# First attention: scores in two row groups of 64 rows, two sequences to a pair of banks

## The chip, the cores and the metric

The kernel runs on one core of a Trainium2 chip. A core has TensorE (PE: matmuls, with weight loads shown apart as PEld), VectorE (DVE), ScalarE (ACT), GpSimd (POOL) and SyncE (SP), each with its own in-order queue of instructions; they wait for each other by semaphores. Matmuls write to PSUM, eight banks of 128 partitions x 512 float32. The metric is the time of one execution on the device in microseconds (us).

## The reference

Two post-norm decoder layers on x of 64 sequences x 64 tokens x 128. What the change touches is the first step, causal self-attention with 16 heads of 8:

```
x = LN(x + attention(x, W_attn, b_attn, W_proj, b_proj))   # 16 heads of 8, causal, S = 64
x = LN(x + experts gated by ctx_512 and tokens)            # 8 experts, all computed
x = LN(x + top-2 of 8 experts)                             # routed
x = LN(x + cumulative mean(x))
x = LN(x + attention over ctx_512)
x = LN(x + top-2 of 8 experts, 4 x 128 wide)               # routed

q, k, v = split(x @ W_attn + b_attn)         # heads of 8
att = softmax(where(causal, q @ k.T / sqrt(8), -inf))
y = (att @ v) @ W_proj + b_proj
```

## The kernel before

The 64 sequences are cut into 8 groups (`GROUPS`) of 8 sequences (`SEQS`), 512 tokens each. Every piece of work is a step such as `("att_scores", g, b)`: group g, sequence b. A step has a part on each engine that `WORK` names for it. Which step comes next on an engine is set by a written-out order: `MERGED` is a string of signs, each a track (`attention()`, `dense()`, `blocks()` and others) and an engine; `merged_work` turns it into one list, and each engine runs its own steps of that list in order. The tracks run interleaved: while PE does first attention of later groups it also does the gated experts of earlier ones (`up`, `down`: L1224 to L1226 and L1242). The routed experts (`s_up` L1266, `s_down` L1287), with POOL's indirect DMAs (`scatter` L681, `gather` L696) around them, fill the second half.

Attention of one sequence goes as follows. `att_keys` (DVE, L888) writes two sequences' masked keys: `k_x` holds the 64 keys 8 times, once for each pair of heads (`PAIRS`), with zeros in the 112 rows that don't belong to that pair. `q_m` holds the queries twice, for even and for odd heads, so 128 columns. `att_scores` on PE (L1175) multiplies them: all 128 rows are contracted, out come 128 x 512 scores of one sequence (parity x query, pair x key). A second matmul (L1178) adds the causal mask from `causal`, in bfloat16. DVE takes the row maximum (L916) and subtracts it (L919), ACT takes the exponential (L771). `att_turn` transposes on PE (L1183), ACT copies to `probsT` (L775), which has 3 slots. `att_values` (L1195) multiplies two sequences' probabilities in four column groups of 32 and also their sums; ACT and DVE form the inverse and `att_heads` (L930 to L935) scales. `att_out` (L1204) projects.

These steps, and the transposes, the routers and others, share four PSUM banks named `light` (`LIGHT = 4`). `LIGHT_USES` says how many a step takes, `given_back` which engine's part of a step frees them. `take(u)` on PE waits until the bank's last user is done (`light_done`). `Order.place_banks` picks the banks from the merged list.

A float32 matmul shows as two records (two passes) in the trace, so 64 score matmuls are 128 records of L1175.

## Time and profile before

| | us |
|---|---|
| median of 3 runs (864.83 to 870.96) | 866.86 |
| the profiled execution | 867.52 |
| its span, first to last instruction | 865.7 |
| PE busy | 731.2 |
| DVE busy | 538.5 |
| ACT busy | 475.7 |
| POOL busy | 387.7 |
| PE, L1175 (scores), 128 records | 72.4 |
| DVE, L888 (masked keys), 32 instructions | 40.1 |

The profile's time stands beside the median as 867.52 to 866.86; 1.8 us of it lie outside the span. Busy times of one engine are the union of its instructions; a matmul's record runs past the start of the next one, so the pace of matmuls is read from start to start. An engine's share of the span says nothing about a stretch; the table by stretch and the chain of waits do.

### The profile page before, as it was taken

How to read it: one execution, taken by the hardware profiler on the slowest of the kernel's cores; microseconds unless marked ns; L12 is line 12 of the kernel's file. 1: busy time of each engine (PE TensorE's matmuls, PEld its weight loads, DVE VectorE, ACT ScalarE, POOL GpSimd, SP SyncE). 2: the span in 40 equal slices, each digit the busy share in tenths (PEclk: the TensorE clock that was granted, in tenths of full speed). 3: DMA queues.
4: the chain of work that ended last, by engine and by line, in shares of the span. 5: the costliest groups of instructions: out<-in, count | busy, mean ns of one | idle time of the engine just before them, and what ended most of it. 6: DMA issues, size and time to landing. Idle time of an engine off the chain costs nothing.

```text
span 865.7 us, 18385 instructions
## 1 busy us (share of the span) xinstructions
PE 731.2 (84%) x5898; PEld 608.5 (70%) x5936; DVE 538.5 (62%) x2028; ACT 475.7 (55%) x1215; POOL 387.7 (45%) x425
## 2 busy tenths in 40 slices
PE   5869989989999999987789979799987898858830
PEld 2446867868688688974578868688977788858730
DVE  3767687777788867576888788664521566504304
ACT  2535446454553755464478745668754687636611
POOL 4706007033065840427793165744076643554233
PEclk9989999999999999999999989879999899989975
DMA  9900000000003203046335412558788766767721
GB/s 298 270 2 14 1 14 1 14 2 13 1 2 89 64 20 87 1 138 175 93 88 150 125 50 83 177 138 251 197 250 255 191 184 171 217 187 217 197 72 52
DMA packets 135662, 98.45 MB, mean 114 GB/s; under 512 B 24080, under 2 KB 119312, under 8 KB 135312
## 3 DMA queue, kind: packets, MB, share of 16 engines
q1 hardware_dynamic: 126656, 77.58, 32.4%
q0 software_dynamic: 8192, 16.79, 6.3%
q10 hardware_dynamic: 720, 2.90, 0.9%
q8 instruction: 50, 0.82, 0.4%
q14 instruction: 44, 0.36, 0.1%
HBM read 70.03 MB, written 27.20 MB: 112 GB/s over the span
## 4 chain that ended last, share of the span: by engine, by line
PE 36%; POOL 19%; issue 15%; DVE 11%; DMA 9%; ACT 4%; SPq 4%; another core or an unknown queue 1%; POOLq 0%; ACTq 0%; DVEq 0%
PE mix L1242 9%; POOL rows_back L696 9%; POOL rows_sorted L681 8%; PE light L1175 4%; PE hid L1266 3%; DMA rows_back<-rows_done,slot 3%; PE hid L1224 2%; PE hid L1225 2%; PE hid L1226 2%; PE mix L1287 2%; PE light L1195 2%; DMA staged<-in_w_in 2%; ACT x_all L797 2%; PE light L1183 2%; PE light L1204 1%
## 5 line engine op out<-in xcount | busy, mean ns | idle before, releaser
L681 POOL DMA_INDIRECT rows_sorted<-x_all,slot x128 | 127.5, 996 | 100.6 <-DVE slot L1051 63.2
L696 POOL DMA_INDIRECT rows_back<-rows_done,slot x128 | 122.1, 954 | 101.9 <-issue 48.8
L828 ACT ACTIVATE hidden_s<-hid,staged 128x128 f32<-128x128 f32 x425 | 120.5, 367 | 80.9 <-PE hid L1266 80.5
L1266 PE MATMUL hid<-rowsT,staged 128*128 128x128 f32 x850 | 121.4, 289 | 21.6 <-DMA staged<-in_w_in 15.1
L1266 PEld LDWEIGHTS hid<-rowsT,staged 128*128 128x128 f32 x850 | 108.9, 201 | 31.7 <-issue 19.4
L1242 PEld LDWEIGHTS mix<-late 128*128 128x128 f32 x1024 | 122.5, 192 | 7.7 <-issue 3.8
L1242 PE MATMUL mix<-late 128*128 128x128 f32 x1024 | 124.7, 276 | 0.2
L1002 DVE TENSOR_TENSOR rows_y<-mix,staged_b 128x128 f32<-128x128 f32 (+2 forms) x107 | 39.3, 369 | 116.7 <-PE mix L1287 115.4
L814 ACT ACTIVATE late<-hid 128x512 f32<-128x512 f32 x128 | 73.5, 595 | 61.7 <-PE hid L1226 58.0
L1287 PE MATMUL mix<-late,hidden_s 128*128 x680 | 92.1, 279 | 4.8 <-ACT hidden_s L828 4.0
L666 POOL TENSOR_SCALAR picked<-gate_src 128x256 f32<-128x256 f32 x64 | 56.9, 889 | 85.1 <-DVE gate L908 82.4
L1287 PEld LDWEIGHTS mix<-late,hidden_s 128*128 128x128 f32 x680 | 83.9, 194 | 8.4 <-issue 8.2
L984 DVE SCALAR_TENSOR_TENSOR z<-mix,gate,z 128x128 f32<-128x128 f32 x224 | 63.0, 344 | 42.4 <-PE mix L1242 41.8
L1175 PE MATMUL light<-k_x,q_m 128*128 128x512 f32 x128 | 72.4, 648 | 8.9 <-issue 4.0
L771 ACT ACTIVATE shifted<-shifted 128x512 f32<-128x512 f32 x64 | 40.2, 628 | 67.3 <-DVE shifted L919 67.1
L1224 PE MATMUL hid<-x_lo,w_hi 128*128 128x512 f32 x128 | 59.6, 466 | 0.3 <-issue 0.2
L916 DVE TENSOR_REDUCE row_max<-light 128x8 f32<-128x512 f32 x64 | 43.9, 687 | 24.9 <-remote 17.1
L797 ACT ACTIVATE x_all<-z,shift,rstd 128x128 f32<-128x128 f32 x128 | 52.5, 485 | 11.1 <-DVE shift L966 11.1
L669 POOL TENSOR_TENSOR picked<-picked,gate_src 128x256 f32<-128x256 f32 x64 | 51.8, 810 | 5.3
L775 ACT ACTIVATE probsT<-light 128x512 f32<-128x512 f32 x64 | 37.5, 585 | 27.9 <-PE light L1183 27.9
L1225 PE MATMUL hid<-x_hi,w_hi 128*128 128x512 f32 x128 | 51.5, 403 | 0.0
L1226 PE MATMUL hid<-x_hi,w_lo 128*128 128x512 f32 x128 | 51.5, 402 | 0.0
(144 smaller groups left out, 1281.1 us busy)
## 6 DMA issues: line engine op xcount, KB each, us to landing
staged<-in_w_in SPq DMA_DIRECT2D x85, 258.0 KB
staged_b<-in_b_out SPq DMA_DIRECT2D x170, 64.0 KB
rows<-rows_sorted SPq DMA_DIRECT2D x38, 256.0 KB
rows_done<-rows_y SPq DMA_DIRECT2D x38, 256.0 KB, 3.3
staged<-in_w_in SPq DMA_DIRECT2D x85, 64.5 KB
rows_sorted<-rows SPq DMA_DIRECT2D x2, 1984.0 KB, 13.0
x_all<-in_x SPq DMA_DIRECT2D x8, 256.0 KB, 6.9
rows_sorted<-x_all,slot POOLq DMA_INDIRECT x128
```

The source lines that it names most:

```text
L681: pool.indirect_dma_start(out=rows_sorted[p], out_offset=bass.IndirectOffsetOnAxis(slot[p, st][:, TILES * k + i, c:c + 1], 0), in_=x_all[: ...
L696: pool.indirect_dma_start(out=rows_back[n % 2][:, c, i], out_offset=None, in_=rows_done[p], in_offset=bass.IndirectOffsetOnAxis(slot[p, st ...
L797: ins = act.activation(x_all[:, g, i], z_of(g, step[2])[:, i], ACT.Identity, bias=shift[k][:, i:i + 1], scale=rstd[k][:, i:i + 1])
L814: act.activation(hidden[:, len(hidden_of) % 2, c], hid[:, n % 2], ACT.Relu).then_inc(hid_done[n % 2], 1)
L828: ins = act.activation(hidden_s[st][:, k % 2, j * P:(j + 1) * P], hid[:, n % 2, j * P:(j + 1) * P], ACT.Relu, bias=staged[st][:, r, place[ ...
L1175: pe.matmul(bank, q_m[:, b].rearrange("p a q -> p (a q)"), k_x[:, b // 2 % 2, b % 2].rearrange("p a k -> p (a k)"), start=True, stop=False ...
L1224: pe.matmul(hid[:, n % 2], w_hi[:, e, cols], x_lo[g % 2][:], start=True, stop=False)
L1225: pe.matmul(hid[:, n % 2], w_hi[:, e, cols], x_hi[g % 2][:], start=False, stop=False)
L1226: pe.matmul(hid[:, n % 2], w_lo[:, e, cols], x_hi[g % 2][:], start=False, stop=True).then_inc(hid_full[n % 2], 1)
L1242: ins = pe.matmul(mix[:, m % 2, i * D:(i + 1) * D], hidden[:, k % 2, c, i * P:(i + 1) * P], w_out[2][:, e, c], start=(c == 0), stop=(c == ...
L1266: ins = pe.matmul(hid[:, n % 2, c * P:(c + 1) * P], weights, rowsT[st][:, c if st == 3 else unit % 4], start=True, stop=True)
L1287: ins = pe.matmul(mix[:, m % 2, i * D:(i + 1) * D], hidden_s[st][:, k % 2, (i + c) * P:(i + c + 1) * P], flat[:, bass.ds(e * (CHUNKS[st] * ...
```

## The change

The heads are split into two halves by rows: rows 0 to 63 hold head pairs 0 to 3, rows 64 to 127 pairs 4 to 7. A score matmul now contracts 64 rows only. For two sequences j = 0, 1 and two halves h = 0, 1 there are four matmuls of 64 rows x 256 columns; half h writes to its own bank, sequence j to that bank's half j. So two sequences fill a pair of banks, each bank with four head pairs of both. `k_x` needs only `PAIRS // 2` copies of the keys (`pair_mask` has 4 columns), half the columns. The causal mask is now added first (it starts the bank), before PE waits for the queries and keys. `att_scores` becomes a step of PE alone, one for two sequences, that takes two `light` banks; the DVE and ACT part becomes `att_shift`, one for each bank, and DVE's gives the bank back. `att_values` reads its tiles from both slots. The semaphore `scores_read` goes; `light_full` serves for it. DVE waits for the turn two back before each row maximum. `MERGED` is written anew for all tracks.

```diff
-ATT_PACK = [("ident", P, P), ("parity", P, 2), ("pair_mask", P, PAIRS), ...
+ATT_PACK = [("ident", P, P), ("parity", P, 2), ("pair_mask", P, PAIRS // 2), ...
...
-            out.append(("att_scores", g, b))
+            if b % 2 == 0:
+                out.append(("att_scores", g, b // 2))
+            out.append(("att_shift", g, b))
...
 MERGED = (
-    "AABDABCABABACEDCCCAACCBBAABBACBACBBACBAABBACDBABCDABBCDBAACDABDACBBAABBBACACCABBBBAACACBBACACACBBBCBCAACHGCC",
+    "AABDABABBCAACEDCCCACCBBAABBABCCBBACBABABBDACBDCABBCDBAACDDABBBACABBBACACCABBBBAACCBBACACABBBCCBCAACHGCHCGAAC",
...
-    k_x = sb("k_x", [P, 2, 2, PAIRS, S])
+    k_x = sb("k_x", [P, 2, 2, PAIRS // 2, S])
...
                 elif kind == "att_q":
                     full(u)
                     if g:
-                        act.wait_ge(scores_read, SEQS * g)
+                        full(order.light["att_scores", g - 1, SEQS // 2 - 1] + 1)
...
-                    if SEQS * g + 2 * n > 2:
-                        dve.wait_ge(scores_read, SEQS * g + 2 * n - 2)
-                    dve.tensor_tensor(k_x[:, n % 2], kT[:, 2 * n:2 * n + 2].unsqueeze(2).to_broadcast([P, 2, PAIRS, S]),
-                                      pair_mask.unsqueeze(1).unsqueeze(3).to_broadcast([P, 2, PAIRS, S]),
+                    if SEQS // 2 * g + n >= 2:
+                        full(order.light[("att_scores", *divmod(SEQS // 2 * g + n - 2, SEQS // 2))] + 1)
+                    dve.tensor_tensor(k_x[:, n % 2], kT[:, 2 * n:2 * n + 2].unsqueeze(2).to_broadcast([P, 2, PAIRS // 2, S]),
+                                      pair_mask.unsqueeze(1).unsqueeze(3).to_broadcast([P, 2, PAIRS // 2, S]),
                                       ALU.mult).then_inc(k_x_done, 1)
...
-                elif kind == "att_scores":
+                elif kind == "att_shift":
                     r = step[2] % 2
                     n = order.count_before("D", step)
+                    u = order.light["att_scores", g, step[2] // 2] + r
+                    if n >= 2:
+                        full(order.light[("att_turn", *divmod(n - 2, SEQS))])
...
                 elif kind == "att_scores":
-                    bank = take(u)
+                    halves = [take(u), take(u + 1)]
+                    for bank in halves:
+                        pe.matmul(bank, identb, causal, start=True, stop=False)
                     if b == 0:
                         read_out(("att_q", g))
-                    if b % 2 == 0:
-                        pe.wait_ge(k_x_done, order.count("D", ("att_keys", g, b // 2)))
-                    pe.matmul(bank, q_m[:, b].rearrange("p a q -> p (a q)"),
-                              k_x[:, b // 2 % 2, b % 2].rearrange("p a k -> p (a k)"), start=True,
-                              stop=False).then_inc(scores_read, 1)
-                    pe.matmul(bank, identb, causal, start=False, stop=True).then_inc(light_full[bank_of[u]], 1)
+                    pe.wait_ge(k_x_done, order.count("D", ("att_keys", g, b)))
+                    for j in range(2):
+                        for h, bank in enumerate(halves):
+                            heads = slice(S * h, S * h + S)
+                            ins = pe.matmul(bank[:, j * G // 2:(j + 1) * G // 2],
+                                            q_m[heads, 2 * b + j].rearrange("p a q -> p (a q)"),
+                                            k_x[heads, b % 2, j].rearrange("p a k -> p (a k)"), start=False, stop=(j == 1))
+                            if j == 1:
+                                ins.then_inc(light_full[bank_of[u + h]], 1)
...
+                    for h in range(2):
+                        read_out(("att_turn", g, 2 * b + h))
                     for j in range(2):
                         n = 2 * b + j
-                        read_out(("att_turn", g, n))
...
-                                                probsT[:, (SEQS * g + n) % SLOTS, i], start=True, stop=True)
+                                                probsT[:, (SEQS * g + 2 * b + i // 2) % SLOTS, 2 * j + i % 2],
+                                                start=True, stop=True)
```

On PE at the program's start, from the values' projection of group 0 (L1141; the matmul operands are listed after the arrow). Before:

```order
L1141 MATMUL light<-att_pack,xT_in 64x128 x16
L1175 MATMUL light<-k_x,q_m 128x512
L1178 MATMUL light<-mask_pack 128x512
L1175 MATMUL light<-k_x,q_m 128x512
L1178 MATMUL light<-mask_pack 128x512
L1183 MATMUL light<-att_pack,shifted 128x128 x4
```

and after the change:

```order
L1148 MATMUL light<-att_pack,xT_in 64x128 x16
L1179 MATMUL light<-mask_pack 128x512 x2
L1186 MATMUL light<-k_x,q_m 128x256 x4
L1195 MATMUL light<-att_pack,shifted 128x128 x4
L1179 MATMUL light<-mask_pack 128x512 x2
```

Two masks and four half-width matmuls of 64 rows stand where two sequences' matmuls and masks alternated; the next pair's scores follow after one turn.

On PE in the interleaved stretch, group 1, around `att_values` of its sequences 2 and 3. Before:

```order
L1175 MATMUL light<-k_x,q_m 128x512
L1178 MATMUL light<-mask_pack 128x512
L1183 MATMUL light<-att_pack,shifted 128x128 x4
L1195 MATMUL light<-probsT,att_pack 32x128 x4
L1195 MATMUL light<-probsT,v_x 32x128 x4
L1195 MATMUL light<-probsT,att_pack 32x128 x4
L1195 MATMUL light<-probsT,v_x 32x128 x4
L1175 MATMUL light<-k_x,q_m 128x512
L1178 MATMUL light<-mask_pack 128x512
L1131 MATMUL light<-xT_in,att_pack 128x512
L1183 MATMUL light<-att_pack,shifted 128x128 x4
L1242 MATMUL mix<-late 128x128 x8
```

and after the change:

```order
L1195 MATMUL light<-att_pack,shifted 128x128 x4
L1256 MATMUL mix<-late 128x128 x8
L1208 MATMUL light<-probsT,att_pack 32x128 x4
L1208 MATMUL light<-probsT,v_x 32x128 x4
L1208 MATMUL light<-probsT,att_pack 32x128 x4
L1208 MATMUL light<-probsT,v_x 32x128 x4
L1179 MATMUL light<-mask_pack 128x512 x2
L1186 MATMUL light<-k_x,q_m 128x256 x4
L1138 MATMUL light<-xT_in,att_pack 128x512
```

The scores of sequence 5 stood ahead of the turn and those of 6 behind the values; now the pair 6 and 7 stands behind the values, and a `down` (L1256) stands between turn and values.

On DVE at the program's start, with the semaphores that each waits for. Before:

```order
L888 TENSOR_TENSOR k_x<-kT,att_pack 128x1024 [waits scores_read]
L916 TENSOR_REDUCE row_max<-light 128x8 [waits light_full3]
L919 TENSOR_TENSOR shifted<-light,row_max 128x512 [waits exp_done,dve_step]
L916 TENSOR_REDUCE row_max<-light 128x8 [waits light_full2]
L919 TENSOR_TENSOR shifted<-light,row_max 128x512 [waits exp_done,dve_step]
```

and after the change:

```order
L892 TENSOR_TENSOR k_x<-kT,att_pack 128x512 [waits light_full3]
L923 TENSOR_REDUCE row_max<-light 128x8 [waits light_full2,light_full3]
L926 TENSOR_TENSOR shifted<-light,row_max 128x512 [waits exp_done,dve_step]
L923 TENSOR_REDUCE row_max<-light 128x8 [waits light_full3,light_full0]
L926 TENSOR_TENSOR shifted<-light,row_max 128x512 [waits exp_done,dve_step]
```

The order is the same, the masked keys have half the columns, and each row maximum waits for a second bank, that of the turn two back.

## Rows read from the trace of the kernel before

**Rows 1.** The page: PE's busy time, its tenths in 40 slices, its granted clock
```profile
PE 731.2 (84%) x5898; PEld 608.5 (70%) x5936; DVE 538.5 (62%) x2028; ACT 475.7 (55%) x1215; POOL 387.7 (45%) x425
PE   5869989989999999987789979799987898858830
...
PEclk9989999999999999999999989879999899989975
```

**Rows 2.** L1175 by stretch: length, PE busy (records), loads, clock, DMA share, GB/s
```profile
0.00:60.00 60.00, 13.89 (x22) 3.92 (x22) 0.92 0.69 205
60.00:340.00 280.00, 44.78 (x82) 12.93 (x82) 0.99 0.08 21
340.00:480.00 140.00, 13.71 (x24) 3.85 (x24) 0.99 0.41 111
```

**Rows 3.** By stretch: length, busy PE, PEld, DVE, ACT, POOL, then clock, DMA
```profile
0.00:60.00 60.00, 39.82 (x280) 22.94 (x286) 33.60 (x56) 23.66 (x46) 26.21 (x36) 0.92 0.69 205
60.00:340.00 280.00, 267.18 (x2236) 211.30 (x2259) 211.87 (x621) 145.21 (x302) 101.23 (x115) 0.99 0.08 21
340.00:480.00 140.00, 122.69 (x1048) 99.58 (x1055) 103.76 (x372) 84.39 (x205) 77.12 (x84) 0.99 0.41 111
```

**Rows 4.** PE's waits from 60 to 340 us: total, times, longest
```profile
PE light L1212 <- DVE headsT L935: 5.0, 3, 1.9
...
PE light L1175 <- DVE shifted L919: 0.9, 4, 0.3
PE light L1183 <- ACT shifted L771: 0.8, 1, 0.8
PE light L1195 <- DVE shifted L919: 0.7, 2, 0.4
```

**Rows 5.** The chain of waits from 60 to 340 us, by line
```profile
by line: PE mix L1242 25.4%; PE light L1175 9.4%; PE hid L1224 7.2%; PE hid L1225 6.4%; PE hid L1226 6.3%; PE light L1195 5.8%; PE light L1183 4.2%; PE light L1141 3.4%; PE light L1204 3.2%; PE light L1131 2.9%; issue 2.9%; DVE z L984 2.4%;
```

**Rows 6.** The chain of waits from 14 to 60 us, by line
```profile
by line: another core or an unknown queue 16.6%; issue 12.7%; DVE row_max L916 12.1%; DVE k_x L888 11.1%; DVE shifted L919 9.3%; PE light L1175 8.6%; DVE inv_err L932 5.1%; DVE v_x L895 3.8%; DVE inv_err L930 3.2%; PE light L1204 2.7%; PE l
```

**Rows 7.** The chain of waits from 340 to 480 us, by line
```profile
by line: issue 30.0%; POOL rows_sorted L681 17.5%; POOL rows_back L696 10.1%; POOL picked L666 4.8%; POOL picked L669 4.2%; PE mix L1287 2.7%; PE mix L1242 2.7%; PE hid L1266 2.6%; DMA rows_back<-rows_done,slot 1.9%; DVE gate L908 1.6%; PE 
```

**Rows 8.** The chain in order of time: start, us, what
```profile
93.19 0.86 PE light L1175 x2
94.05 0.22 PE light L1178
...
94.49 0.23 PE hid L1225
```

**Rows 9.** Timeline of PE and its loads near 164 us: start, us, instructions
```profile
163.52 0.39 PE L1226 MATMUL hid<-x_hi,w_lo 128*128 128x512 f32 x1
...
163.84 0.43 PE L1195 MATMUL light<-probsT,att_pack 128*32 128x128 f32 x8
...
164.09 0.40 PE L1195 MATMUL light<-probsT,v_x 128*32 128x128 f32 x8
...
164.52 0.40 PE L1195 MATMUL light<-probsT,v_x 128*32 128x128 f32 x8
...
164.85 0.30 PEld L1175 LDWEIGHTS light<-k_x,q_m 128*128 128x128 f32 x2 [0.20 <-issue]
164.85 1.13 PE L1175 MATMUL light<-k_x,q_m 128*128 128x512 f32 x2
```

**Rows 10.** The loads of L1175: ns least, median, most; first and last start
```profile
L1175 PEld LDWEIGHTS light<-k_x,q_m x128: 186/190/338, 18.6 to 459.2; 128*128 128x128 f32 x128
```

**Rows 11.** DVE groups by line and form: busy us, mean ns, idle before
```profile
L919 DVE TENSOR_TENSOR shifted<-light,row_max 128x512 f32<-128x512 f32 x64 | 44.3, 692 | 2.2
L916 DVE TENSOR_REDUCE row_max<-light 128x8 f32<-128x512 f32 x64 | 43.9, 687 | 24.9 <-remote 17.1 <-PE light L1178 7.1
...
L932 DVE SCALAR_TENSOR_TENSOR inv_err<-inv_err,inv_sum 128x256 f32<-128x256 f32 x32 | 15.3, 478 | 1.1
L888 DVE TENSOR_TENSOR k_x<-kT,att_pack 128x1024 f32<-128x1024 f32 x32 | 40.1, 1255 | 5.4 <-ACT kT L747 5.4
```

71 lines of the change are left out of this document (36 added, 35 removed), and 1 row of the table WORK.

## The prediction

> **What bounds the kernel now.** I read the page first. TensorE (PE) is busy 84% of the span, and its row of tenths stands at 8 or 9 in most slices before slice 17, with the clock at full speed [rows 1]. The table by stretch makes this sharper: I cut the span where the kind of work changes. First attention has all its score matmuls before 480 us, and of the 128 records (two for a float32 matmul, so 64 sequences) 22 lie before 60 us, 82 in 60 to 340 and 24 in 340 to 480 [rows 2]. In 60 to 340 PE is busy 267.18 of 280 us, 95%, while VectorE (DVE) is at 211.87 and ScalarE at 145.21 [rows 3]. PE's waits there are small and scattered; the largest, on the layer norm's transpose, is 5.0 us in three pieces [rows 4]. The chain of waits says the same: in that stretch its shares are nearly all PE lines, the scores' L1175 with 9.4% of it [rows 5]. So a microsecond of PE work taken out of 60 to 340 is nearly a microsecond of time, if nothing else is late next.
>
> Before 60 us it is otherwise. PE is busy 39.82 of 60 us [rows 3], and the chain there is DVE's: row maximum 12.1%, key masking L888 11.1%, subtraction 9.3%, L1175 only 8.6% [rows 6]. From 340 to 480 the chain is mostly POOL (scatters and gathers, and their "issue" gaps), though PE is still busy 122.69 of 140 us [rows 3, 7]. After 480 us nothing that the change edits runs.
>
> **The scores on PE.** Today one sequence costs 0.86 us of back-to-back PE time in L1175 (two passes of 512 columns, 0.43 each) and 0.22 in the causal mask L1178 [rows 8], so a pair costs 2 x 1.08 = 2.16 us. The change keeps two masks of 512 columns for a pair (0.44) and puts four matmuls of 64 rows x 256 columns in place of two of 128 x 512. A pass of 256 columns is half of 0.43, about 0.215. Four matmuls are eight passes: 1.72 us if they follow each other, 0.86 if the lower and the upper 64 rows work at the same time.
>
> No row of this trace shows two row groups at once. The nearest shows column groups at once: L1195 sends eight passes of 128 columns to four column groups, and such a set follows the last after 0.215 us (164.09, and 164.52 two sets later) [rows 9]. One pass of 128 columns is a quarter of 0.43, 0.107 us; eight in a row would be 0.86 us, so the four groups overlap fully, even though every float32 matmul has two passes. I take full overlap for row groups too, 0.86 us a pair, since each group has its own rows, its own weights and its own bank; the other end is 1.72.
>
> A change of the array's shape costs something: L1226 starts at 163.52 [rows 9] and would be followed after 0.23, as its like L1225 is [rows 8], but L1195 starts at 163.84; L1195's last eight start at 164.52 and would be done feeding at 164.74, but L1175 starts at 164.85 [rows 9]. That is 0.1 us at each of the two changes, and a pair of the new form has two (into 64 rows and out again): 0.20 us. So a pair is 0.44 + 0.86 + 0.20 = 1.50 us in place of 2.16, a gain of 0.66; over 32 pairs 21 us of PE time. With the groups one after another it is 2.36, a loss of 0.20 a pair.
>
> The weights are the second limit to look at. Two loads of L1175 take 0.30 us together [rows 9] and 0.19 each [rows 10], so the second starts 0.11 behind the first; a pair now has eight loads, 0.88 us at that pace, level with the 0.86 of its columns. I therefore add nothing. The Trainium skill speaks against hoping for less (TensorE: Matmul & The Clock Gate, LDWEIGHTS): a load's time goes by its columns, and half the rows don't shorten it. By that page of the Trainium skill (Why this matters for your kernels) four row tiles measured 3.07 times and not 4 times the speed; scaled to two, an estimate of 1.53 times, a pair's columns would take 1.12 us, the gain would be 0.40, and the time about 5 us above my forecast. No run shown here has such a row.
>
> **By stretch.** In 60 to 340 there are 82 / 2 = 41 sequences, 20.5 pairs: 20.5 x 0.66 = 13.5 us of PE work less. With PE 95% busy I take 13.
>
> **Key masking on DVE.** L888 takes 1.26 us on average for 1024 columns. The nearest rows for 512 are L919 with 0.692 (which reads PSUM) and, downwards, L932 with 0.478 for 256 [rows 11]; I take 0.69, the higher, so 0.57 less each, 18 us of DVE in all. That is worth time only where DVE leads the chain: L888's 11.1% of the 46 us in 14 to 60 is 5.1 us, and 45% of it (0.57 of 1.26) is 2.3. L1175's part there gains nothing, because the first row maximum now waits for both banks of a pair (0.44 + 0.86 + 0.10 = 1.4) and not for one sequence (1.08). I take 2 us. The ends are 4, and a loss of 2: 0.3 us of latency at each of the six pairs takes L888's part back, and a wait for the second bank comes on top.
>
> **340 to 480.** 24 records are 6 pairs, 4.0 us of PE work. POOL's DMA instructions hold the chain for a good part of this stretch [rows 7]; their start hangs on routing and so on PE before, but their own pace doesn't change. I take 1 us; ends 0 and 4.
>
> **What is added.** PE must have both banks before the first mask of a pair: one instruction waits for two light_done semaphores, and behind it on PE's in-order queue stand the turns, `up` and `down` of the same engine. Four light banks serve all of it. In a pair the two banks come free at different times, and the second is often the bank of the last `att_shift`, 1.4 us of DVE later (L916 and L919, 0.69 each [rows 11]). In 60 to 340 the places stand about 13 us apart (280 / 20.5) and feed-forward matmuls lie between, so most are covered; the waits on the light path that PE shows today in that stretch and that belong to scores, turns and values are all small, the largest three 0.9, 0.8 and 0.7 us [rows 4]. I charge 3 us more, ends 0 and 20. `att_values` now waits for both copies of a pair at its start; a later turn stands between already, so nothing. DVE's new wait before each row maximum, for the turn two back, is an old one made explicit (the subtraction waited for the exponential of the same turn); nothing. `k_x` may be refilled when a pair two back is done, as before. The rest of the program is ordered anew by the table: POOL takes `gather` of group 0 ahead of part 1's scatters, for example. I can't price that and give it 0, plus or minus 4.
>
> **Sum.** 13 + 2 + 1 - 3 + 0 = 13 us. The profiled execution took 867.52 (span 865.70 and 1.8 around it), so 854.5; it lies 0.7 above the median of 866.86. Against the median that is 853.9; I say 854.
>
> **Rivals.**
> (a) *The row groups don't overlap*, so the change doesn't do what it says. A pair costs 2.36: 20.5 x 0.20 = 4 us more in the middle, 1 after, 2 back from DVE and 3 for banks: 867 + 6 = 873. With half an overlap eight passes take 1.29, the gain is 0.23 a pair, and 20.5 x 0.23 + 2 + 0.5 - 3 = 4 us are left: 863. For it: no row shows two row groups. Against it: column groups overlap fully with the same two passes. The figure for four tiles that the Trainium skill gives in TensorE: Matmul & The Clock Gate is a case between half and full, at about 859.
> (b) *Banks: the pair waits.* PE stands before the masks until DVE has read the other bank. It decides from 0.66 us of new wait per pair, where the gain is gone. If PE waits one whole `att_shift` (0.69 + 0.69 = 1.38) at each pair, the middle loses 20.5 x (1.38 - 0.66) = 15 us, the rest balances: 882; at 1.0 us a pair 867 + 7 = 874, slower. For it: four banks, and a pair takes half of them. Against: 13 us between pairs, and DVE idle a quarter of that stretch.
> (c) *All of it arrives.* DVE's 18 us also loosen 60 to 340, the bank waits don't come, and 340 to 480 gives its 4: 13.5 + 4 + 4 = 21.5, so 845.
> (d) *Given back later.* The first 340 us are 14 shorter, but POOL and the weight transfers after 480 wait on other things: 862 to 866.
>
> **How the numbers follow.** Forecast as summed, 846 to 861: 0.55. (c) 0.12. (a) 0.05 with no overlap and 0.06 with part of it. (b) 0.11. (d) 0.11. About 1% (8.7 us) is what a measurement of this kernel tells from no change. Faster by more needs less than 858.2: the forecast's case nine times in ten and all of (c), with a little of the partial (a): 0.64. Slower by more than 1%, above 875.5, comes from (b) mostly, and a bit of (a): 0.10. The rest, 0.26, is within 1%. The range leaves out half of (c)'s far end and the far ends of (a) and (b): 842 to 870.
>
> **What the profile after would show.** If right: the 64-row line's records of the upper and lower group start within some 10 ns of each other, the pair's eight passes span about 0.86 us, PE's busy time falls by 15 to 25 us, and `up` of group 5 stands some 13 us earlier. L888's successor takes 0.65 to 0.70. If (a): the records of a pair follow each other over 1.7 us. If (b): the list of PE's waits has the mask's line on the subtraction with tens of microseconds. If (d): the stretch from the first `s_up` of stage 6 to the end is longer than before by what was gained. I would be wrong above all if the overlap of column groups doesn't carry over to row groups, or if two banks at once is dearer than it looks.

## The result, and the profile after

The changed kernel takes 875.29 us, median of 16 runs (868.65 to 878.61); the kernel before, run beside it, 867.37 (860.35 to 872.83). The ratio is 1.0085, with a 95% interval of 1.0058 to 1.0113. A second comparison on another chip gave 1.0061 [1.0033, 1.009] (r5_changed, below). So it is 0.6 to 0.9% slower, clear of the noise. The prediction was 854, range 842 to 870. The time lies outside it, on the other side of no change.

The page of the changed kernel's profile, its busy times, PE's tenths and its granted clock:

```profile
PE 725.4 (83%) x6064; PEld 612.0 (70%) x6064; DVE 521.5 (60%) x2028; ACT 478.4 (55%) x1215; POOL 378.1 (43%) x425
...
PE   4768989999898999996799969899996889868630
...
PEclk9789999999999999996799988999998899979875
```

PE's busy time fell by 5.8 us only (731.2 before [rows 1]) where I expected 15 to 25, but a busy time is the union of records that run past each other, and it grows where the clock is low: the mean granted clock of this execution is 0.923, before 0.943. The clock row has a 7 in its second slice and a 6 and a 7 in slices 19 and 20, where [rows 1] has 9s.

The table by stretch (length, busy PE, PEld, DVE, ACT, POOL with their records, then clock, DMA share, GB/s):

```profile
0.00:60.00 60.00, 38.26 (x290) 22.47 (x291) 26.56 (x48) 23.26 (x45) 24.25 (x36) 0.86 0.69 205
60.00:340.00 280.00, 261.60 (x2383) 214.22 (x2382) 203.71 (x612) 149.09 (x312) 95.08 (x114) 0.98 0.10 27
340.00:480.00 140.00, 124.65 (x983) 100.85 (x982) 103.77 (x407) 80.30 (x189) 76.19 (x85) 0.90 0.31 87
```

Against [rows 3]: in 60 to 340 PE is busy 5.6 us less and DVE 8.2, the clock is 0.98 in place of 0.99. In 0 to 60 the clock fell from 0.92 to 0.86, in 340 to 480 from 0.99 to 0.90.

One pair in the chain in order of time (start, us, what), near 94 us; [rows 8] is the same place before:

```profile
94.10 0.43 PE light L1179 x2
94.53 1.06 PE light L1186 x8
95.60 0.48 PE light L1195 x3
```

And in the timeline of PE (the second row is all eight passes of a pair; [rows 9] answers to it):

```profile
93.94 0.59 PE L1179 MATMUL light<-mask_pack 128*128 128x512 bf16 x2
94.47 1.13 PE L1186 MATMUL light<-k_x,q_m 64*128 64x256 f32 x8
95.53 0.44 PE L1195 MATMUL light<-att_pack,shifted 128*128 128x128 f32 x2
```

So the row groups work side by side. A stretch of 0.03 us at 94.47 holds two of the eight passes (0.49 us), and the pair's scores take 1.06 us with their change of shape, where one sequence alone took 0.86. Chain pieces give 0.43 + 1.06 = 1.49 us for a pair, predicted 1.50; from the first mask's start to the turn's start it is 95.53 - 93.94 = 1.59. Either way it was 2.16 before.

The groups of the masks and scores (busy us, mean ns, idle before), and of DVE's row maximum; then who waits for L1186, and the keys' line:

```profile
L1186 PE MATMUL light<-k_x,q_m 64*128 64x256 f32 x256 | 40.0, 435 | 3.9 <-ACT q_m L758 2.7 <-DVE k_x L892 1.2
...
L1179 PE MATMUL light<-mask_pack 128*128 128x512 bf16 x64 | 20.3, 401 | 7.2 <-ACT probsT L779 5.4 <-DVE x_lo L978 1.5 <-DVE z L953 0.3
```

```profile
L923 DVE TENSOR_REDUCE row_max<-light 128x8 f32<-128x512 f32 x64 | 43.9, 687 | 39.6 <-PE light L1186 39.0
```

```profile
L1186 PE MATMUL light<-k_x,q_m x256: 376/376/793, 18.8 to 473.0; 64*128 64x256 f32 x128
...
  DVE row_max L923: 39.0, 22
```

```profile
L892 DVE TENSOR_TENSOR k_x<-kT,att_pack x32: 674/683/1361, 18.0 to 457.5; 128x512 f32<-128x512 f32 x32
```

L1186's busy time is 40.0 us where L1175 had 72.4. The masked keys take 0.683 us, predicted 0.69. What is new is the idle time ahead of the row maximum, 39.6 us where [rows 11] has 24.9. Nearly all of it (39.0) ends with L1186, so DVE's new wait for the turn two back is hardly ever the last.

PE's waits from 60 to 340 us, then from 385 to 435 us (total, times, longest):

```profile
PE light L1156 <- DVE ctx_tok L905: 6.4, 2, 3.5
PE light L1218 <- DVE headsT L942: 1.9, 1, 1.9
...
PE light L1179 <- ACT probsT L779: 1.8, 1, 1.8
PE light L1195 <- DVE shifted L926: 1.6, 2, 1.0
```

```profile
PE light L1171 <- ACT ctxT L763: 3.3, 1, 3.3
PE light L1350 <- ACT probs L849: 2.7, 1, 2.7
PE light L1195 <- ACT shifted L775: 2.5, 1, 2.5
PE light L1179 <- ACT probsT L779: 2.2, 1, 2.2
```

The second list belongs to this stretch (the table by stretch again, of the changed kernel and then of the kernel before):

```profile
385.00:435.00 50.00, 35.39 (x273) 24.76 (x272) 32.80 (x126) 22.71 (x51) 36.24 (x37) 0.73 0.25 72
```

```profile
385.00:435.00 50.00, 37.65 (x303) 27.20 (x306) 36.30 (x105) 23.55 (x57) 37.90 (x38) 0.97 0.51 142
```

PE is busy 35.4 of 50 us, at a clock of 0.73, where it was 37.7 at 0.97. Where the time went is read from the start of each group's first `up` (L1224 before, L1238 after): group 0 at 71.5 us before and 75 after, group 5 at 339 and 341, group 6 at 425 and 435, group 7 at 516 and 523, the end at 866 and 870. So 3.5 us are lost at the start; the middle, from group 0's to group 5's, takes 266 us where it took 268, but with routed work ahead of time in it (the first `s_up` at 317 us, before at 329); and from 341 to 435 it takes 94 us where it took 86. In that last stretch PE runs the serial steps of attention for groups 6 and 7 and of group 0's second layer, since the feed-forward and routed work that stood between them before has been done already. What follows 435 gets 5 us back.

### The profile page after: what moved, and what is told of

Its sections match the earlier page's. It is cut to its first block, busy times and chain, and to the rows that moved or that the text cites. A ratio compares the mean times of both kernels' runs of the same rounds, so it can differ in the third digit from the quotient of the medians.

```text
span 870.4 us, 18743 instructions
## 1 busy us (share of the span) xinstructions
PE 725.4 (83%) x6064; PEld 612.0 (70%) x6064; DVE 521.5 (60%) x2028; ACT 478.4 (55%) x1215; POOL 378.1 (43%) x425
## 4 chain that ended last, share of the span: by engine, by line
PE 57%; DVE 14%; issue 7%; POOL 7%; DMA 6%; ACT 5%; SPq 3%; POOLq 0%; DVEq 0%; ACTq 0%
PE mix L1256 12%; PE hid L1280 6%; POOL rows_back L700 6%; PE mix L1301 5%; PE hid L1238 4%; PE light L1186 4%; PE hid L1239 3%; PE hid L1240 3%; PE light L1195 3%; PE light L1208 3%; DMA rows_back<-rows_done,slot 2%; ACT x_all L801 2%; PE light L1179 1%; PE light L1226 1%; DVE stats L957 1%
## 5 line engine op out<-in xcount | busy, mean ns | idle before, releaser
L685 POOL DMA_INDIRECT rows_sorted<-x_all,slot x128 | 125.0, 977 | 116.6 <-DVE slot L1058 79.1
L1256 PEld LDWEIGHTS mix<-late 128*128 128x128 f32 x1024 | 122.1, 192 | 6.9 <-issue 3.9
L1256 PE MATMUL mix<-late 128*128 128x128 f32 x1024 | 125.5, 277 | 0.0
L923 DVE TENSOR_REDUCE row_max<-light 128x8 f32<-128x512 f32 x64 | 43.9, 687 | 39.6 <-PE light L1186 39.0
L1238 PE MATMUL hid<-x_lo,w_hi 128*128 128x512 f32 x128 | 59.2, 462 | 1.9 <-issue 1.8
L1195 PE MATMUL light<-att_pack,shifted 128*128 128x128 f32 x256 | 44.4, 307 | 12.4 <-ACT shifted L775 7.3
L673 POOL TENSOR_TENSOR picked<-picked,gate_src 128x256 f32<-128x256 f32 x64 | 47.4, 741 | 5.3
```

The costliest lines, as they stand in the source:

```text
L685: pool.indirect_dma_start(out=rows_sorted[p], out_offset=bass.IndirectOffsetOnAxis(slot[p, st][:, TILES * k + i, c:c + 1], 0), in_=x_all[: ...
L1195: ins = pe.transpose(bank[:, i * P:(i + 1) * P], probs[:, b % 2, i * P:(i + 1) * P], ident)
L1238: pe.matmul(hid[:, n % 2], w_hi[:, e, cols], x_lo[g % 2][:], start=True, stop=False)
L1256: ins = pe.matmul(mix[:, m % 2, i * D:(i + 1) * D], hidden[:, k % 2, c, i * P:(i + 1) * P], w_out[2][:, e, c], start=(c == 0), stop=(c == ...
```

## The experiments

Ratios are to the kernel before on the same chip, with 95% intervals. In what follows "halved" means 256 columns in place of 512; "pair" means two sequences' scores in a row on PE; the two tables are `MERGED` of before and of after.

**r1_before_order.** After's instructions in before's table: the odd sequences' score steps are taken out of PE's row, so that each pair stands where its even sequence stood.

```diff
-    MERGED = (the table of after)
+    MERGED = (the table of before, without PE's steps ("att_scores", g, odd))
```

> The changed kernel with the order of the kernel before: its table with the odd sequences' score steps of PE dropped, everything else in the old order. Theory 1, the new table gives the gain back: about 0.985 of before (854), as forecast. Theory 2, the pair itself costs (two banks at once, PE and DVE taking turns in the first 75 us): about as the changed kernel, 1.00 to 1.01. Theory 3, PE's work in first attention isn't on what sets the end: within 0.5% of before, whatever the order.

1.0262 [1.0213, 1.0311], 890.36 us. PE's waits from 60 to 340 us, in that run:

```profile
PE light L1179 <- DVE shifted L926: 9.5, 6, 3.1
PE light L1132 <- DVE shifted L926: 3.8, 4, 1.3
PE light L1195 <- DVE shifted L926: 3.1, 5, 0.9
```

It is slower than every theory said. The new table does not give the gain back, it saves 15 us. The pair of banks costs: the mask that opens a pair waits 9.5 us for DVE to read a bank, in six pieces. That is my rival (b), in the old table; in the changed kernel's list above the mask's line never waits for the subtraction L926.

**r1_pool_order.** After's table, but POOL's steps stand in before's order (group 0's `gather` behind part 1's scatters again).

```diff
-    MERGED = (after; on POOL: gather of group 0 ahead of part 1's scatters)
+    MERGED = (after; POOL's steps in the order of before)
```

> The changed kernel with POOL's steps alone in the order of before (scatters of part 1 ahead of the gather of group 0, and the two other exchanged places). If the 12 us by which those scatters start later (385 to 398 us) are what was lost: 8 to 12 us faster than the changed kernel, 0.995 to 1.0 of before. If they only reflect starvation that comes anyway: as the changed kernel, 1.0085.

1.0579 [1.0523, 1.0635], 919.31 us. Neither expectation came. PE waits 41.6 us in 340 to 480, 29.2 of them in one wait of a turn for ACT, and the mean clock of the execution falls to 0.906. POOL's old places don't fit the rest of the new table; what its new places cost or give by themselves, this run doesn't show.

**r1_half_both.** Before's kernel and table, single banks, scores and keys halved; the other half of each bank holds only the mask, so half of the head pairs have no scores. The mask comes first in the bank, and the waits of keys and queries go by `light_full`, as in the changed kernel.

```diff
-                    pe.matmul(bank, q_m[:, b]..., k_x[:, b // 2 % 2, b % 2]..., start=True, stop=False)
-                    pe.matmul(bank, identb, causal, start=False, stop=True)
+                    pe.matmul(bank, identb, causal, start=True, stop=False)
+                    pe.matmul(bank[:, 0:G // 2], q_m[:, b]..., k_x[:, b // 2 % 2, b % 2, 0:PAIRS // 2]..., start=False, stop=True)
...
-                    dve.tensor_tensor(k_x[:, n % 2], ...
+                    dve.tensor_tensor(k_x[:, n % 2, :, 0:PAIRS // 2], ...
```

> The kernel before, its order and its single banks, with half the columns in each score matmul (256 of 512 get scores, the others hold the mask alone) and half the columns of masked keys. So it leaves out the scores of head pairs 4 to 7. PE has 0.43 x 64 = 27 us less, DVE 18 us less, nothing else changes. Theories 1 and 2: 0.975 to 0.98 of before. Theory 3: 0.995 to 1.0.

0.9757 [0.9705, 0.9809], 846.84 us: 21 us less. The same sums that I used for the change would say 0.86 x 20.5 = 17.6, and 2, and 1, so 21 us. The total agrees, but not term by term: in its trace (an execution of 853.08 us, 6 above the median) group 0's first `up` comes 5 us earlier, where I had 2, and the middle is 12 us shorter, where I had 17.6. That the total is met is partly luck.

**r1_full_rows.** The changed kernel with `heads = slice(0, P)` in place of 64 rows: its four matmuls a pair contract 128 rows and follow each other, so the scores hold other heads' products.

```diff
-                            heads = slice(S * h, S * h + S)
+                            heads = slice(0, P)
```

> The changed kernel with all 128 rows contracted in its four matmuls of a pair, so that they can't overlap (each sums over both halves of the heads, so the scores are others). PE gets 0.86 - 0.30 = 0.56 us a pair more, 18 us in all. If PE's work sets the time: 12 to 18 us slower than the changed kernel, 1.022 to 1.03 of before. Theory 3: within 4 us of the changed kernel, 1.008 to 1.013.

1.0178 [1.0133, 1.0224], 883.23 us. In its chain a pair's eight passes are one piece:

```profile
91.81 1.73 PE light L1186 x8
```

1.73 us in place of 1.06, so the row groups save 0.67 a pair, 21 us of PE's time in all. They are worth 8 us (1.0178 to 1.0085). One reason is visible: with the longer matmuls the clock is 1.00 from 0 to 60 (0.86 in the changed kernel), and group 0's first `up` starts at 72 us and not 75. So the row groups gain about 11 us behind that point and lose 3 ahead of it. The time lies between the two expectations.

**r2_half_scores.** As r1_half_both, but DVE writes all keys.

```diff
-                              k_x[:, b // 2 % 2, b % 2].rearrange(...), start=True, ...
+                              k_x[:, b // 2 % 2, b % 2, 0:PAIRS // 2].rearrange(...), start=False, ...
```

> As r1_half_both, but with all columns of the masked keys on DVE: only PE's 27 us are taken out. It leaves out the scores of head pairs 4 to 7. If PE's work is nearly all of the 21 us that r1_half_both won: 0.98. If DVE's 18 us had half of it: 0.987.

0.9908 [0.9871, 0.9946], 856.46 us. 27 us of PE work are worth 8 us by themselves; with DVE's 18 us taken as well (r1_half_both) it is 21. That is less than either expectation for PE. Neither engine's work is on the path alone.

**r2_pair_half.** The changed kernel and its table, but each bank gets one 128-row matmul of 256 columns for its own sequence: a pair costs PE what two sequences cost in r1_half_both, and there is no change of shape. Half of the head pairs have no scores.

```diff
-                    for j in range(2):
-                        for h, bank in enumerate(halves):
-                            ... 64 rows x 256 columns, four in all
+                    for h, bank in enumerate(halves):
+                        pe.matmul(bank[:, 0:G // 2], q_m[:, 2 * b + h]..., k_x[:, b % 2, h]..., start=False, stop=True)
```

> The changed kernel, its table and its pairs of banks, but with one matmul of 128 rows x 256 columns in each bank: no change of the array's shape, and the same PE work per pair as r1_half_both (0.43 for masks, 0.86 for scores, 1.29 us in place of 1.59). It leaves out the upper four head pairs of the first and the lower four of the second sequence. It splits the 28 us between the changed kernel and r1_half_both. If the shape changes and loads are what costs (0.3 us x 32 = 10 us of PE): 0.99 or better. If pairs of banks, with the order that they ask for, cost: 5 us or less off the changed kernel, 1.00 to 1.01.

0.9938 [0.9912, 0.9963], 860.68 us. PE's and DVE's instructions on the scores are those of r1_half_both, at 0.9757. The difference, 0.0181 or 16 us, is what the pair and its table cost; I had charged 3 and 0. What is left to the changed kernel, 1.0085 - 0.9938, is 13 us for 0.25 us more a pair (1.49, here 0.38 + 0.86 in the chain). The ratio falls between the two expectations: both things cost. One thing beside PE's time differs. Here a sequence's bank is full after its own matmul; in the changed kernel both banks are written to until the last of the eight passes. Where DVE is ready, the first row maximum of a pair starts 0.70 us after the pair's first score matmul here and 1.23 there, and DVE's idle time ahead of its row maxima is 23.1 us here, 39.6 there and 44.4 in r1_full_rows:

```profile
L923 DVE TENSOR_REDUCE row_max<-light 128x8 f32<-128x512 f32 x64 | 43.9, 685 | 23.1 <-PE light L1184 22.4
```

```profile
L923 DVE TENSOR_REDUCE row_max<-light 128x8 f32<-128x512 f32 x64 | 43.9, 686 | 44.4 <-PE light L1186 44.2
```

**r2_fillers.** The changed kernel with mask matmuls that nobody reads ahead of 14 of PE's waits (2 to 12 of them, 89 in all), to keep PE busy before 75 us and between 385 and 435 us.

```diff
+FILL = {("att_turn", 0, 0): 8, ("att_turn", 0, 2): 4, ..., ("x_turn", 0): 10}
...
+                for _ in range(FILL.get(step, 0)):
+                    pe.matmul(bank, identb, causal, start=True, stop=True)
```

> The changed kernel with 2 to 12 mask matmuls of 512 columns more in front of 14 waits of PE (before 70 us and in 385 to 430 us), each into the bank that the step has just taken and overwrites: work that fills waits and keeps PE busy. If the low clock of these two stretches (17 and 27 us at half speed) costs: 4 to 10 us faster than the changed kernel, 0.997 to 1.004 of before. If the waits alone cost: as the changed kernel or up to 5 us slower.

1.002 [0.9992, 1.0049], 867.56 us, 6 us less than the changed kernel. The table by stretch of this run, and of the changed kernel:

```profile
0.00:75.00 75.00, 55.54 (x473) 35.20 (x480) 42.66 (x89) 33.20 (x67) 29.57 (x44) 1.00 0.58 168
```

```profile
0.00:75.00 75.00, 47.37 (x389) 29.85 (x389) 38.16 (x81) 28.93 (x58) 24.45 (x37) 0.86 0.57 168
```

The clock is 1.00 in place of 0.86 before 75 us, and group 0's first `up` starts at 69 us in place of 75. From 385 to 435 it rises from 0.73 to 0.91, but group 5's to group 6's `up` takes 92 us in this run and 94 in the other. So most of the 6 us come from the start.

**r2_mask_rows.** The changed kernel with the causal mask added in the same two row groups, each bank's from its own 64 rows of `causal` through a doubled 64-row identity.

```diff
-                    for bank in halves:
-                        pe.matmul(bank, identb, causal, start=True, stop=False)
+                    for h, bank in enumerate(halves):
+                        rows_h = slice(S * h, S * h + S)
+                        pe.matmul(bank, identh[rows_h], causal[rows_h], start=True, stop=False)
```

> The changed kernel with the causal masks of a pair in the two row groups too (64 rows each, weights with two identities side by side), so both run at once: 0.21 us less a pair, 7 us of PE. By r1_full_rows (18 us of PE for 8 us of time): 3 us faster than the changed kernel, 1.005. If the order decides alone: as the changed kernel, 1.0085.

0.9955 [0.9926, 0.9983], 862.37 us: below the kernel before. Two pieces of its chain make one pair:

```profile
96.39 0.32 PE light L1180 x2
96.71 0.86 PE light L1187 x8
```

1.18 us a pair in place of 1.49; times 32 that is 10 us, and the time is 11 us less. The starts in PE's timeline tell what went:

```profile
96.00 0.39 PE L1241 MATMUL hid<-x_hi,w_lo 128*128 128x512 f32 x1
96.32 0.39 PE L1180 MATMUL light<-mask_pack 64*128 64x512 bf16 x2
96.54 1.03 PE L1187 MATMUL light<-k_x,q_m 64*128 64x256 f32 x8
97.50 2.05 PE L1257 MATMUL mix<-late 128*128 128x128 f32 x16
```

Both changes of shape are still there: the mask starts 0.32 us behind L1241, whose likes follow after 0.23, and L1257 starts 0.96 behind the scores' first pass, 0.10 more than their 0.86. What went is one mask's 0.21 us and about 0.10 inside the scores: the second two passes start 0.216 us behind the first two here, and 0.320 in the changed kernel, where the passes come straight behind a matmul of 128 rows. Where DVE is ready, the first row maximum now starts 1.13 us after the pair's first score matmul (1.23 in the changed kernel), DVE's idle time ahead of its row maxima is 29.3 us (39.6), and group 0's first `up` starts at 70 us in place of 75, with 13.7 us at half clock before 75 in place of 20.5. So the 11 us need not be PE's 10 us of work alone, and this run doesn't separate the parts.

**r3_rows_fill.** r2_mask_rows with the fillers of r2_fillers, so the edits of both.

> The changed kernel with the causal mask in two row groups too (as r2_mask_rows) and with idle mask matmuls ahead of 14 of TensorE's waits (as r2_fillers). Both cures worked alone: 0.9955 with rows, and 1.002 in place of 1.0085 with fillers. If they cure two things (work on the pair, and a low clock in 0 to 75 and 385 to 435 us), their gains add: 0.9955 - 0.0065 = 0.989, 857 us. If the shorter masks only left the same idle stretches, or the fillers now stand in the way of work, it stays at 0.995 or goes above.

0.9927 [0.9895, 0.9959], 861.43 us. The gain over r2_mask_rows is 0.0028, within the intervals; the two cures don't add up as expected (0.989). Of the kernels that compute all scores it has the lowest ratio, not separated from r2_mask_rows.

**r3_late_take.** r2_pair_half, but PE takes the second bank only after the first sequence's matmul.

```diff
-                    halves = [take(u), take(u + 1)]
-                    for bank in halves:
-                        pe.matmul(bank, identb, causal, start=True, stop=False)
+                    for h in range(2):
+                        bank = take(u + h)
+                        pe.matmul(bank, identb, causal, start=True, stop=False)
+                        pe.matmul(bank[:, 0:G // 2], q_m[:, 2 * b + h]..., ...)
```

> r2_pair_half (one 128-row matmul of 256 columns a bank, the other half of the columns only masked, so outputs miss those scores) against the old order with the same arithmetic is 0.9938 against 0.9757: 15 us for the same instructions. Here TensorE takes the second bank of a pair only after the first sequence's matmul, and that sequence's row maximum can start 0.22 us earlier; the order of steps is that of r2_pair_half. Theory 'two banks at the start' (my rival b): most of the 15 us comes back, 0.980 to 0.985. Theory 'the place of the steps' (two sequences side by side and turns and values behind them, wherever the banks are taken): 0.990 to 0.994.

0.9852 [0.9808, 0.9897], 856.38 us, against 0.9938 with both banks first (another chip), just outside the first theory's range. That is 7 us, give or take 4, for the wait for the second bank and the first sequence's delay of 0.22 us together; nothing else differs, and the run doesn't part the two.

**r3_before_keys.** Before, with halved keys and full score matmuls; the other half of `k_x` is set to zero once.

```diff
+            pool.memset(k_x[:], 0.0).then_inc(cleared, 1)
...
-                    dve.tensor_tensor(k_x[:, n % 2], ...
+                    dve.tensor_tensor(k_x[:, n % 2, :, 0:PAIRS // 2], ...
```

> The kernel before, with keys written to half the columns only (the other half is set to zero once, so those pairs' scores are missing) and all score matmuls whole. Halving only the score matmuls gave 0.9908, halving both 0.9757. Theory 'VectorE's keys are worth more than the 2 us that I charged, about as much as TensorE's part': 0.983 to 0.987 (11 to 15 us for 18 us of VectorE work). Rival 'they are only worth something once TensorE is relieved as well': 0.994 to 0.998.

0.9935 [0.9903, 0.9966], 863.33 us: 5.6 us for DVE's 18. It is just below the rival's range and outside the theory's.

**r3_full_keys.** The changed kernel, each key written twice.

```diff
-        k_x = sb("k_x", [P, 2, 2, PAIRS // 2, S])
+        k_x = sb("k_x", [P, 2, 2, PAIRS, S])
```

> The changed kernel, except that VectorE writes each masked key twice again (1024 columns a time in place of 512, the second half unread): 18 us more of VectorE work in 32 pieces of 0.57. Theory 'the changed kernel waits on the way through VectorE (scores to row maximum to subtraction), so keys count there': 1.020 to 1.026. Rival 'VectorE's time is covered once pairs start together': 1.009 to 1.012.

1.0127 [1.008, 1.0174], 879.46 us: 4 us above the changed kernel, within the intervals of each other. The rival's range ends at 1.012; if DVE's keys are worth anything here, it is some 4 us.

**r4_tok_early.** The changed kernel; for groups 1, 5 and 7 `att_v` and `ctx_tok` stand on DVE ahead of `ln_stats` of the group before.

```diff
-    DVE: att_out 4, ln_stats 4, att_v 5, ctx_tok 5, ln_scale 4
+    DVE: att_out 4, att_v 5, ctx_tok 5, ln_stats 4, ln_scale 4
```

> The changed kernel with three steps of VectorE's row moved: for groups 1, 5 and 7 the values' and the tokens' conversion (L899, L905) ahead of the layer norm of the group before, as the old table has them. In the trace of the changed kernel TensorE waits 6.4 us in 60 to 340 for L905 in two pieces (1.9 us before), its largest wait there. Theory 'part of the loss is that wait, which the new table makes': 0.5% less, 1.002 to 1.005. Rival 'the wait only moves, since the layer norm and with it the feed-forward block come later': 1.007 to 1.011.

1.009 [1.005, 1.013], 875.96 us. The waits show why (PE, 60 to 340 us):

```profile
PE light L1226 <- ACT x_all L801: 6.2, 5, 2.8
PE light L1156 <- DVE ctx_tok L905: 3.3, 2, 1.6
```

The wait for L905 fell from 6.4 to 3.3 us, and the one for the layer norm rose from 1.8 to 6.2. The largest wait of the list was worth nothing: the chain to `up` runs through the layer norm that the step had been put behind.

**r4_late_before_order.** r3_late_take's instructions in the table of r1_before_order.

> The instructions of r3_late_take (single 128-row matmuls of 256 columns, the pair's second bank taken after the first's matmul) in the table of the kernel before, where the pair stands at the place of its even sequence. Against r1_half_both (0.9757) only the odd sequence's matmul stands earlier; against r3_late_take (0.9852) only the table differs. If the new table costs what is left between those two: 0.975 to 0.980. If it is the pairing itself, which asks for a bank early in any table: 0.985 or more, and more than 0.99 where the old table has turns and values in between that free the bank.

1.0 [0.9965, 1.0035], 868.53 us. Against r1_half_both (0.9757) the odd sequence's scores stand beside the even one's, and with that go the changed kernel's placing of banks and its waits (`att_values` for both copies, DVE for the turn two back). Together that costs 21 us in the old table, and the new table takes 13 of them back (0.9852). Among PE's waits in 60 to 340 us these are for DVE to free banks:

```profile
PE light L1132 <- DVE shifted L926: 3.2, 4, 2.2
PE light L1191 <- DVE shifted L926: 2.7, 3, 1.7
PE light L1179 <- DVE shifted L926: 2.5, 2, 1.3
```

In r1_half_both the waits on L919, the same subtraction, are 2.5 us in all in that stretch.

**r4_late_mask and r5_late_mask.** The changed kernel with the first mask issued ahead of the wait for the second bank. The second run has the changed kernel itself beside it on one chip (r5_changed).

```diff
-                    halves = [take(u), take(u + 1)]
-                    for bank in halves:
-                        pe.matmul(bank, identb, causal, start=True, stop=False)
+                    halves = []
+                    for h in range(2):
+                        halves.append(take(u + h))
+                        pe.matmul(halves[h], identb, causal, start=True, stop=False)
```

> The changed kernel, with the first bank's mask issued before TensorE waits for the second bank; the scores still wait for both. It hides at most one mask (0.22 us) a pair. If the wait for the second bank is what costs: 32 x up to 0.22 = up to 7 us less, 1.001 to 1.005. If the banks are mostly free by then: 1.007 to 1.010.

> The changed kernel itself, beside r5_late_mask on one chip, since r4_late_mask (1.0024) and the changed kernel (1.0085) were timed on different chips and their traces reach every step within 2 us of each other. Both theories: 1.006 to 1.011.

> The kernel of r4_late_mask again, beside the changed kernel. If the wait for the second bank at a pair's start costs time in the changed kernel: 0.4 to 0.7% below r5_changed. If the banks are free by then, as the same waits in both traces say: within 0.3% of it, and r4_late_mask's 5 us were the difference of chips.

r4_late_mask: 1.0024 [0.9994, 1.0055]. On the second chip 1.0018 [0.9988, 1.0048], 870.35 us, and the changed kernel 1.0061 [1.0033, 1.009], 873.75 us. On one chip it is 3.4 us less, 0.4%. The wait for the second bank costs in the changed kernel too, and moving one mask hides some of it. In the first pair of traces all idle time ahead of the masks falls from 7.2 to 4.1 us (3.3 to 1.4 in 60 to 340), about what is gained; in the second pair from 10.7 to 10.2 only. So the traces don't agree on where. Most of this waiting (5.4 of 7.2 us in the changed kernel) ends with ACT's copy of a turn (L779), which frees the turn's bank, and not with DVE's subtraction (the row of L1179 above).

**r4_before_fill.** The kernel before with the fillers of r2_fillers.

> The kernel before with the idle mask matmuls of r2_fillers at the same steps. Before, TensorE runs at half clock for 13.7 us in 0 to 75 and 3.4 us in 340 to 500; in the changed kernel it was 27.3 and 27.3, and fillers gave back 6 us there. Theory 'the fillers mend a loss that the change brought': 0.996 to 1.001 here. Rival 'they would help any kernel of this form': 0.990 to 0.994, and then the clock explains none of the difference between before and after.

1.0008 [0.9981, 1.0036], 868.45 us: nothing. Its clock is 1.00 before 75 us as well (0.91 without fillers), and group 0's first `up` is at 73 us, before 72. So the fillers' 6 us mend something that the change brought. (My expectation has 27.3 us at half clock before 75 us for the changed kernel; its trace has 20.5, and that of r5_changed 27.1.)

## Why the prediction was wrong

I forecast 13 us less and it became 7 to 8 more, a miss of 21. Without pairs the same terms give 21 less, and r1_half_both measured that. So the miss lies in two steps on top of it: pair of banks and order together cost 16 us where I charged 3, and the 64-row form of a pair cost 13 where my terms charged 5 (21 less 13 + 2 + 1).

**The pair's time: right, but not what it is worth.** I took full overlap of the row groups, 0.10 for each change of shape, and nothing for the eight loads: 1.50 us. The chain shows 1.49. From start to start it is 0.09 more: going into 64 rows costs 0.10 ahead of the passes and 0.10 among them. From 94.47 to 95.53, less 0.10 for the change back, the columns take 0.96, nearer to full overlap (0.86) than to none (1.72), and 0.86 in r2_mask_rows. By my estimate from the figure of the Trainium skill for four row tiles (TensorE: Matmul & The Clock Gate, Why this matters for your kernels) they would have taken 1.12 us. Rival (a) falls: r1_full_rows is the changed kernel without overlap, and it has 1.73 where this has 1.06. But the 0.25 us a pair that this form takes over r2_pair_half's came to 13 us of time, 0.4 us a pair. I had looked at the delay of the first row maximum only in 14 to 60 us, as an end of the keys' term; it comes at every pair (1.23 us behind the first score matmul where DVE is ready, 0.70 in r2_pair_half), and DVE's idle time ahead of it grew by 16.5 us.

**"A microsecond of PE work taken out of 60 to 340 is nearly a microsecond of time": too strong.** I rested it on PE's 95% and on its share of the chain [rows 3, 5]. From group 0's first `up` to group 5's it is 268 us before. Halving the scores alone takes 17.6 us of PE work out of it and leaves 260: 0.4 us for one. Halving the keys too gives 256, that is 12 us. (These are single executions, 4 us below and 6 above their medians.) In the changed kernel the row groups' 0.67 x 20.5 = 13.7 us give 8 (274 in r1_full_rows, 266): 0.6 for one. The light path is a loop through PE, DVE and ACT, and the idle time ahead of DVE's row maximum (24.9 us before [rows 11]) said that DVE waits in it too; I had read only PE's side. As a sum for PE and DVE together the terms came out right, since r1_half_both gave the 21 that they predict for it; that two errors, too much for PE and too little for DVE, made up for each other is luck.

**Key masking, 2 us (ends 4 and -2): too small.** Alone it is 5.6 us before (r3_before_keys) and 4 after (r3_full_keys, not separated from zero), and 21 - 8 = 13 when PE has been relieved as well; the 7 us between 13 and 5.6 are hardly clear of the three intervals. I read it in 14 to 60 us only.

**Banks, 3 us (ends 0 and 20): the step that failed, with the order's 0 (plus or minus 4).** Pair and table together cost 16 us (r1_half_both to r2_pair_half). Of it 7 are both banks at the pair's start (r3_late_take); the rest is the two sequences side by side, 21 us in a table that was not made for it and 8 in the new one. So the price of banks was nearer to rival (b), at 0.11 of my chances, than to mine: 16 / 32 = 0.5 us a pair over the whole, where (b) had 0.66 and more in 60 to 340. Its mechanism did not come as I wrote it. Its sign was tens of microseconds on the mask's line for DVE's subtraction; the changed kernel has none there in 60 to 340, and 7.2 us of idle time ahead of the masks in all, mostly for ACT's copies. In the old table the sign is half there, 9.5 us on the mask's line. My argument against (b) was 13 us between pairs and small waits [rows 4]. Those waits belong to a kernel in which each sequence took its bank at a place where turns and values stood in between; that this is why they were small is my reading, no run shows it by itself. That one sequence can't simply use both row groups in its own bank is a rule of the Trainium skill (TensorEngine Tiling (Array Packing), Restrictions and Gotchas: different row tiles write to different banks); no run here tried it.

**The order "can't be priced, 0".** Two readings show that it mattered. The new table makes pairs bearable (13 to 15 us better than the old one with the same instructions). And it moved routed work ahead into the middle: the time that the middle gained was used up there, and 341 to 435 became 8 us longer with a clock of 0.73 in its second half. That stretch belongs to the table: it is 92 to 95 us in r1_full_rows, r2_pair_half, r3_late_take and r2_mask_rows too, and 84 to 88 in the runs with the old one. That is close to rival (d), given back later, only earlier than I placed it. r1_pool_order says that POOL's part can't be put back alone. What a table written for r1_half_both's or r2_mask_rows' step costs would give was not tried.

**The clock: not in my sum.** There are 20.5 us at half clock (1.2 GHz) before 75 us in place of 13.7, and 27.3 in place of 3.4 from 340 to 500. The first changes with the scores' form: r1_full_rows has 3.4 there and r2_mask_rows 13.7, though two traces of the changed kernel itself lie 7 apart (27.1 in r5_changed). The second is not the short matmuls' doing alone: it is 27.3 with the long matmuls of r1_full_rows as well, and 6.8 in r1_before_order, which has the short ones in the old table. But r1_half_both, in the old table too, has 20.9, so what sets it stays open. Keeping PE busy gives 6 us back in the changed kernel (r2_fillers) and none in the one before (r4_before_fill).

**The account.** From the kernel before: halving without pairs -21; pair in the old table +21; new table -13; both banks at the start +7; 64-row groups with their 0.25 us a pair, and the clock with it, +13. That is +7 because each ratio stands in it twice, so that it agrees with the result confirms no step. The steps come from several chips, each with the kernel before beside it, and each difference has 4 to 6 us either way. What stays open: how the 13 us of the last step divide. 0.25 x 32 is 8 us of PE work; the later first row maximum and the low clock at the start are candidates for the rest, and no run parts them. r2_mask_rows takes 11 of the 13 back.

## What to carry over

A pair of banks is the price of two row groups: count what the second bank and the first result's delay cost in a kernel with four banks, before the matmul time. Put the small matmuls next to them into the same shape (here the mask): the two changes of shape stay, but the mask's time halves and the passes start on time, and that made this change a gain of 0.5%. Before counting on a busy engine's share, halve its work and its neighbour's work, apart and together: here 8 and 6 us apart made 21 together (16 to 26 by its interval).

## What the runs showed of the hardware

- Both row groups' float32 passes run side by side: 1.06 us for eight passes of 64 rows x 256 columns behind a matmul of 128 rows, 0.86 behind one of the same shape (r2_mask_rows), 1.73 for eight of 128 rows (r1_full_rows).
- The bfloat16 mask as 64 rows x 512 columns, twice, takes 0.32 us ahead of the scores for both banks, where two of 128 rows take 0.43, and the scores behind it 0.86 in place of 1.06 in the chain. A change of shape stays on either side of the pair, 0.09 and 0.10 us; what keeping one shape saves is half of the masks' time and 0.10 us between the first passes.
- Filler matmuls raised the granted clock from 0.86 to 1.00 over the first 75 us. They were worth 6 us in the changed kernel, and nothing in the kernel before, whose clock they raised from 0.91 to 1.00 in the same stretch.
- PE's waits by name can mislead by their size: 3.1 us taken off the largest wait came back as 4.4 us on another (r4_tok_early), and a mask moved ahead of a wait saved 3 to 5 us, of which one pair of traces shows 3.1 ahead of the masks and the other 0.5 (r4_late_mask, r5_late_mask).
